# A four-layer graph network: the first encoder scores made by column pieces inside layer 0's tail

## What was changed

The first four tiles of head 0 in encoder order (`EARLY`, source tiles 0 to 3) are made by ScalarE in three column pieces, of 768, 384 and 204 columns. The first two pieces are issued inside layer 0's tail, the third when `frow` is complete. So that their slots are free, the exponentials of layer 0 hold 18 slots (in `rinv`, `gb` and `ga`) where they held 26, and the order of ScalarE's, VectorE's and TensorE's work in layer 0 is changed to fit. The score row of head 1 is made and copied in the tail as well, in PSUM banks 0 to 2, in place of two stretches of filler matmuls (`keep_clock`), and the calls that made it at the start of the encoder go away. The node degrees (11 small matmuls and four small VectorE operations) move from between the two halves of the encoder's elu to just ahead of the encoder's MLP, with the wait for them. Parts of the diff that only declare semaphores, shift a count or drop the old calls are left out.

```diff
@@ -197,7 +198,7 @@
         LN_GROUPS = (GROUPS, PASSES, GROUPS, GROUPS)
         LN_BASE = tuple(sum(len(g) for g in LN_GROUPS[:k]) for k in range(4))
 
-        MISC = [("frow", hd, c) for hd in range(1, H) for c in range(NC)]
+        MISC = [("frow", hd, c) for hd in range(2, H) for c in range(NC)]
         ER = -(-T // 4)
 
         NPS = len(PASSES)
...
@@ -227,15 +228,20 @@
                 return n
             return 2 * T + KEPT.index(n) if n in KEPT else None
         SW = 3 * P
-        HELD, LEAD = 26, 4
+        HELD, LEAD = 18, 4
 
         def e0_slot(n):
 
-            k = n % HELD
-            if k < 14:
-                return ring[:, k * SW:(k + 1) * SW]
-            buf, m = (rinv, gb)[(k - 14) // 6], (k - 14) % 6
+            buf, m = (rinv, gb, ga)[n % HELD // 6], n % 6
             return buf[:, m // 3 * NP + m % 3 * SW:m // 3 * NP + (m % 3 + 1) * SW]
+
+        EARLY = (0, 1, 4, 5)
+        MADE_ENC = tuple(n for n in range(NE) if n not in EARLY)
+
+        def early_piece(k):
+
+            a = (0, 2, 3)[k] * SW
+            return a, ((2, 3)[k] * SW if k < 2 else W) - a
 
         def arg_slot(n):
...
@@ -475,6 +481,8 @@
                     act.wait_ge(tile_arg, n + 1)
                     if n >= HELD:
                         act.wait_ge(tile_used, n - HELD + 1)
+                    elif n == 12:
+                        act.wait_ge(xb_mm, T)
                     act.activation(e0_slot(n)[:, 0:w], arg_slot(n)[:, 0:w], ACT.Exp, bias=srt[:, j:j + 1],
                                    scale=-1.0).then_inc(tile_exp, 1)
...
@@ -511,56 +519,82 @@
             cast(10)
             act.wait_ge(scores_ready, 1)
             act.wait_ge(cast_dve, CD)
+            def early(n, k):
+
+                hd, j = ORDER[n]
+                a, w = early_piece(k)
+                e = enc_slot(n)[:, a:a + w]
+                act.activation(e, frow[:, a:a + w], ACT.Tanh, bias=f2[:, j:j + 1], scale=0.5).then_inc(early_tanh, 1)
+                act.wait_ge(early_tanh, len(EARLY) * k + EARLY.index(n) + 1)
+                done = act.activation(e, e, ACT.Exp, scale=0.5)
+                if k == 2:
+                    done.then_inc(tile_exp, 1)
+
             score_exps(0, 8)
             copy_aggregate(0)
-            score_exps(8, 14)
+            score_exps(8, 12)
             copy_aggregate(1)
-            score_exps(14, 19)
             copy_aggregate(2)
             act.wait_ge(xb_added, 2 * T)
             act.activation(gates, gates, ACT.Tanh, scale=0.5).then_inc(gate_tanh, 1)
             act.wait_ge(gate_attn, 1)
-            for t in range(T):
+            for t in range(3):
                 act.activation(xb[:, t * D:(t + 1) * D], xb[:, t * D:(t + 1) * D], ACT.Copy,
                                scale=attn[:, t + T:t + T + 1]).then_inc(xb_scaled, 1)
-            score_exps(19, 23)
+            score_exps(12, 16)
+            for t in range(3, T):
+                act.activation(xb[:, t * D:(t + 1) * D], xb[:, t * D:(t + 1) * D], ACT.Copy,
+                               scale=attn[:, t + T:t + T + 1]).then_inc(xb_scaled, 1)
+            score_exps(16, 23)
             mix_tanh(0)
-            score_exps(23, 26)
+            score_exps(23, 27)
             norm_apply(1, groups=(0,))
-            score_exps(26, 28)
+            score_exps(27, 31)
             copy_pass(0)
-            score_exps(28, 31)
+            score_exps(31, 34)
+            mix_tanh(1)
+            score_exps(34, 35)
             copy_frow0(0)
-            mix_tanh(1)
-            score_exps(31, 34)
+            score_exps(35, 37)
             norm_apply(1, groups=(1,))
-            score_exps(34, 38)
+            score_exps(37, 42)
             copy_pass(1)
-            score_exps(38, 41)
+            score_exps(42, N0)
             copy_frow0(1)
-            score_exps(41, 42)
+            act.wait_ge(f2_copied, 2)
+            act.wait_ge(frow_ready, 2)
+            early(0, 0)
             mix_tanh(2)
-            score_exps(42, N0)
+            early(1, 0)
+            early(4, 0)
+            early(5, 0)
             norm_apply(1, groups=(2,))
             copy_pass(2)
             mix_tanh(3)
             copy_frow0(2)
+            act.wait_ge(frow_ready, 3)
+            early(0, 1)
+            early(1, 1)
             norm_apply(1, groups=(3,))
             copy_pass(3)
+            early(4, 1)
             copy_frow0(3)
+            early(5, 1)
 
             def enc_tanh(n):
 
                 hd, j = ORDER[n]
-                if n >= 3:
+                if n >= 6:
                     act.wait_ge(tile_exp, BE + n - 2)
-                act.wait_ge(frow_ready, NPS + NC * hd)
+                if hd == 1:
+                    act.wait_ge(frow1_ready, NC)
+                act.wait_ge(frow_ready, NPS + NC * max(hd - 1, 0))
                 act.activation(tt[:, (n % 3) * W:(n % 3 + 1) * W], frow[:, hd * W:(hd + 1) * W], ACT.Tanh,
                                bias=f2[:, hd * T + j:hd * T + j + 1], scale=0.5).then_inc(tile_tanh, 1)
 
             def enc_exp(n):
 
-                act.wait_ge(tile_tanh, n + 1)
+                act.wait_ge(tile_tanh, MADE_ENC.index(n) + 1)
                 if n >= 8:
                     act.wait_ge(tile_used, BE + freed(n - 8))
                     act.wait_ge(ring_saved, BE + n - 7)
...
@@ -582,8 +616,17 @@
 
             act.wait_ge(f2_copied, NPS)
             act.wait_ge(tile_used, BE)
-            enc_tanh(0)
-            for n in range(NE):
+            act.wait_ge(frow_ready, NPS)
+            early(0, 2)
+            early(1, 2)
+            enc_tanh(2)
+            enc_tanh(3)
+            enc_exp(2)
+            enc_exp(3)
+            early(4, 2)
+            early(5, 2)
+            enc_tanh(6)
+            for n in range(6, NE):
                 if n + 1 < NE:
                     enc_tanh(n + 1)
                 enc_exp(n)
...
@@ -883,11 +926,10 @@
             copy_aggregate(0)
             masks(6, 10)
             add_bias(0, 4)
-            masks(10, 13)
+            masks(10, 12)
             copy_aggregate(1)
-            masks(13, 16)
+            add_bias(4, 8)
             link(dve.tensor_scalar(x[:, :], x[:, :], 0.5, None, ALU.add))
-            add_bias(4, 8)
             copy_aggregate(2)
             add_bias(8, T)
             dve.wait_ge(gate_tanh, 1)
...
@@ -905,31 +947,37 @@
                 note(dve.tensor_scalar(ncol[:, a:a + F], cv[:, i], -1.0, None, ALU.mult))
                 link(dve.tensor_scalar(ncol[:, a + F:a + 2 * F], cv[:, i], -1.0, -1.0, ALU.mult, ALU.add))
             dve.sem_inc(ncol_ready, 1)
-            masks(16, 21)
+            def copy_frow1(c):
+
+                a, n = CH[c]
+                dve.wait_ge(frow1_mm, c + 1)
+                dve.tensor_copy(frow[:, W + a:W + a + n], ps[:, c, 0:n]).then_inc(frow1_ready, 1)
+
+            masks(12, 21)
             mix_pass(0)
-            masks(21, 23)
+            masks(21, 25)
             update_pass(0)
-            masks(23, 29)
+            masks(25, 31)
             mix_pass(1)
-            masks(29, 31)
+            masks(31, 33)
+            update_pass(1)
             copy_f2(0)
-            update_pass(1)
-            masks(31, 39)
+            masks(33, N0)
+            copy_f2(1)
             mix_pass(2)
-            masks(39, 40)
-            copy_f2(1)
-            masks(40, 41)
             update_pass(2)
-            masks(41, N0)
             mix_pass(3)
             copy_f2(2)
             update_pass(3)
+            copy_frow1(0)
+            copy_frow1(1)
             copy_f2(3)
+            copy_frow1(2)
 
             def degrees():
 
                 dve.wait_ge(deg_mm, 1)
-                link(dve.tensor_scalar(dmax, ps[:, 7, 384:384 + T], 1.0, None, ALU.max))
+                link(dve.tensor_scalar(dmax, ps[:, 2, 384:384 + T], 1.0, None, ALU.max))
                 link(dve.reciprocal(dinv, dmax))
                 note(dve.tensor_scalar(deg1, dmax, 1.0, None, ALU.add))
                 link(dve.tensor_scalar(ndeg1, dmax, -1.0, -1.0, ALU.mult, ALU.add))
...
@@ -952,7 +1000,7 @@
                 for c, (a, n) in enumerate(CH):
                     b = misc("frow", hd, c)
                     dve.tensor_copy(frow[:, hd * W + a:hd * W + a + n], ps[:, b, 0:n]).then_inc(frow_ready, 1)
-                    dve.wait_ge(frow_ready, NPS + NC * (hd - 1) + c + 1)
+                    dve.wait_ge(frow_ready, NPS + NC * (hd - 2) + c + 1)
                     dve.sem_inc(misc_read, 1)
 
             def mask_range(n0, n1):
...
@@ -1118,7 +1165,9 @@
                 scale(1, c)
                 dve.wait_ge(scaled, NC + c + 1)
                 part_stats(1, c, gb)
-            batch_coefs(0, 1, E_G, E_B)
+            batch_var(1)
+            degrees()
+            batch_cols(0, 1, E_G, E_B)
             for c in range(NC):
                 affine_part(0, 1, c, gb, gb)
             dec_masks(0, 1)
...
@@ -1423,6 +1471,12 @@
                 last.then_inc(f2_mm, 1)
```

(38 more changed lines are left out.)

## What the kernel has to compute

```python
h = jnp.maximum(_layernorm(x), 0.0)
x = x + L0(h, adj)             # e = where(adj, exp(-leaky_relu(s_left_i + s_right_j)), 0); (e @ h) / sum(e); gates; sigmoid
X = jnp.maximum(_layernorm(x), 0.0)
# layer 1, four heads hd of 64 features
Xw = einsum("hnd,hde->hne", Xh, W)
f1, f2 = Xw @ V[:, 0], Xw @ V[:, 1]
sig = sigmoid(f1[:, :, None] + f2[:, None, :])
att = softmax over the neighbours of sig    # local and long-range patterns are the same adj here
Xa = att @ Xw
Xn = batchnorm(Xa) ; emb = batchnorm(elu(Xn @ Wm.T + bm) + Xn)      # encoder
Y = att @ emb, per head, then W.T, elu, and a second such block       # decoder
# layers 2 and 3 follow; layer 2 uses deg = max(sum(adj != 0), 1)
```

## The kernel as it stood

| | before |
|---|---|
| time, median of 3 executions | 534.52 us (533.3 to 534.93) |
| the profiled execution, its own time | 536.28 us |
| its span | 534.4 us |
| mean granted TensorE clock | 0.959 |
| busy, TensorE matmul | 478.9 us (90%) |
| busy, VectorE | 344.8 us (65%) |
| busy, ScalarE | 291.7 us (55%) |
| line 558 (tanh of the encoder and decoder scores), 44 | 62.0 us |
| ScalarE busy, 120 to 130 us of the span | 3.57 us |
| ScalarE busy, 140 to 180 us of the span | 40.00 us |
| TensorE busy, 140 to 145 and 145 to 150 us | 1.97 and 2.25 us |

### One profiled run, no edit

The page is one execution under the profiler, slowest core; times in us unless marked ns, Lnnn a source line. Parts: engine busy times, 40 slices in busy tenths (PEclk is TensorE's granted clock), DMA queues, the critical chain, the costliest instruction groups (busy, mean ns, idle before and its releaser), DMA issues.

```text
span 534.4 us, 6748 instructions
## 1 busy us (share of the span) xinstructions
PE 478.9 (90%) x2481; PEld 290.3 (54%) x2481; DVE 344.8 (65%) x728; ACT 291.7 (55%) x384; POOL 24.0 (4%) x53
## 2 busy tenths in 40 slices
PE   3999899998597997999896999996789989999996
PEld 2845688887232332333453343356346867677784
DVE  6767568664466778888788774668836765362443
ACT  4773253353899899997386888262421342222221
POOL 3000001001000000000000000000110110000000
PEclk9999999999878898999997999998599999999998
DMA  8940000000233333532801978500000000000001
GB/s 296 411 163 0 1 1 0 2 0 0 85 124 158 156 158 152 213 149 119 282 25 38 325 240 292 200 0 0 2 0 2 0 1 0 2 31 0 31 0 46
DMA packets 15658, 49.49 MB, mean 93 GB/s; under 512 B 2370, under 2 KB 7436, under 8 KB 15628
## 3 DMA queue, kind: packets, MB, share of 16 engines
q1 hardware_dynamic: 15628, 49.09, 24.7%
HBM read 29.64 MB, written 19.44 MB: 92 GB/s over the span
## 4 chain that ended last, share of the span: by engine, by line
PE 62%; DVE 16%; issue 7%; ACT 7%; DMA 4%; POOL 2%; SPq 0%; DVEq 0%; ACTq 0%
PE ps L1810 9%; PE ps L1395 9%; PE ps L1676 8%; PE ps L1341 7%; PE ps L1796 6%; PE ps L1553 6%; PE ps L1370 4%; PE ps L1720 3%; PE ps L1562 3%; ACT sb_tt L558 3%; DMA sb_ring<-spill 1%; DVE sb_ga L1109 1%; DVE sb_bnst L1023 1%; DMA sb_wt<-in_mats 1%; ACT sb_h L446 1%
## 5 line engine op out<-in xcount | busy, mean ns | idle before, releaser
L558 ACT ACTIVATE sb_tt<-sb_frow,sb_f 128x1356 f32<-128x1356 f32 x44 | 62.0, 1412 | 0.1
L1810 PE MATMUL ps<-sb_shared,sb_ring 128*128 128x257 f32 (+1 forms) x242 | 59.7, 383 | 2.3 <-DVE sb_ring L1235 2.3
L668 ACT ACTIVATE sb_ring<-ps 128x384 f32<-128x384 f32 (+1 forms) x44 | 19.9, 452 | 64.9 <-PE ps L1796 64.9
L1553 PE MATMUL ps<-sb_ring,sb_h 128*64 128x512 f32 (+1 forms) x144 | 49.1, 631 | 5.9 <-DVE sb_ring L963 5.9
L1676 PE MATMUL ps<-sb_shared,sb_h 128*64 128x512 f32 x132 | 51.9, 549 | 2.1 <-DMA sb_shared<-spill 1.0
L1676 PE MATMUL ps<-sb_ring,sb_h 128*64 128x512 f32 x132 | 52.0, 550 | 0.0
L1235 DVE SCALAR_TENSOR_TENSOR sb_ring<-sb_adj_t,sb_epsv,sb_ring 128x384 f32<-128x384 f16 (+1 forms) x44 | 24.7, 570 | 41.7 <-ACT sb_ring L668 41.7
L446 ACT ACTIVATE sb_h<-sb_x,sb_nmr,sb_rstd 128x256 f32<-128x256 f32 x44 | 23.6, 589 | 49.0 <-POOL sb_nmr L403 49.0
L1810 PEld LDWEIGHTS ps<-sb_shared,sb_ring 128*128 128x128 f32 (+1 forms) x242 | 43.0, 186 | 10.3 <-issue 3.0
L1796 PE MATMUL ps<-sb_shared 128*128 128x384 f16 (+1 forms) x264 | 44.2, 307 | 1.2 <-ACT sb_shared L660 1.2
L963 DVE TENSOR_TENSOR sb_ring<-sb_ring,sb_adj_t 128x1356 f32<-128x1356 f32 x24 | 37.1, 1568 | 10.0 <-ACT sb_ring L567 9.7
(11 more groups left out here) (196 smaller groups left out, 835.5 us busy)
## 6 DMA issues: line engine op xcount, KB each, us to landing
sb_shared<-spill SPq DMA_DIRECT2D x22, 678.0 KB, 5.5
spill<-sb_shared SPq DMA_DIRECT2D x15, 678.0 KB, 3.1
spill<-sb_ring SPq DMA_DIRECT2D x11, 678.0 KB, 3.2
sb_ring<-in_adj_t SPq DMA_DIRECT2D x4, 678.0 KB, 9.1
sb_ring<-spill SPq DMA_DIRECT2D x4, 678.0 KB, 7.2
sb_tt<-in_adj_t SPq DMA_DIRECT2D x3, 678.0 KB, 13.3
sb_rinv<-in_adj_t SPq DMA_DIRECT2D x2, 678.0 KB, 16.3
sb_gb<-in_adj_t SPq DMA_DIRECT2D x2, 678.0 KB, 18.6
```

What stands on the lines that cost most here:

```text
L558: act.activation(tt[:, (n % 3) * W:(n % 3 + 1) * W], frow[:, hd * W:(hd + 1) * W], ACT.Tanh, bias=f2[:, hd * T + j:hd * T + j + 1], scale= ...
L1553: pe.matmul(ps[b * DH:(b + 1) * DH, c, 0:w], h[:, j * D + hd * DH:j * D + (hd + 1) * DH], enc_slot(n)[:, a:a + w], start=start, stop=stop)
L1810: last = pe.matmul(ps[0:rows_, pass_banks(p) + k, 0:D + 1], ring[:, j * SW + k * P:j * SW + k * P + rows_], h3[:, j * H0:j * H0 + D + 1], ...
```

## A guess before measuring

The prediction took ScalarE to bound the kernel where the change acts, at the encoder's start. From 534.5 us, less 6.0 for the tiles, plus 0.5 for the tail, less 0.4 for the degrees: 528.6 us, range 526.0 to 532.0 us.

## On the chip

Run time went down by 1.5%.

| | before | after |
|---|---|---|
| time, median of 4 executions | 533.99 us (533.3 to 534.93) | 526.44 us (526.21 to 528.58) |
| the profiled execution, its own time | 536.28 us | 526.61 us |
| its span | 534.4 us | 524.6 us |
| busy, ScalarE | 291.7 us | 295.1 us |
| busy, TensorE matmul | 478.9 us | 474.1 us |

The ratio of the times is 0.9853, with a 95% interval of 0.9824 to 0.9882: the kernel is 7.6 us faster at the median, and 6.3 to 9.4 us by the interval. The profiled executions stand 9.8 us apart in span, because the one of before was 2.3 us above its median. What is read from the two traces has to be cut up by places, so that this scatter is seen apart from the change.

What follows compares the result with a forecast made beforehand.

Steps and rivals of the forecast that it cites:

- the main term: Start of the encoder: ScalarE sets the pace, so four tiles made mostly in the tail shift the encoder 6.0 us earlier.
- the one of the degree operations: End of the encoder: moving the node degrees takes them out of the chain, worth 0.5 us at most.
- the loss counted in the tail: Layer 0's tail: pieces delay pass 2 by about 1 us, the last pass mixes earlier; 0.5 us lost.
- The 0.1 us at the batch norm: Ahead of the encoder's MLP: the moved degree operations add a little time at the batch norm.
- The strongest way to the other side: Tail and encoder start: passes slip 4 us, lower TensorE clock costs 4 us more: 537 us; slower by over 0.3%: 0.04.
- The decoder's loads: Decoder: part of the gain could be lost waiting for tiles read back from memory; no size given.

## Afterwards

### Why the prediction was right or wrong

The forecast was 528.6 us with 526.0 to 532.0 us, and faster at 0.88. Measured were 526.44 us, so direction and range held, the range by 0.4 us. The sum was 5.9 us and 7.6 us were measured; the main term held, the one of the degree operations was far too small, the loss counted in the tail wasn't there, and a gain in TensorE's clock wasn't foreseen. All three errors made the forecast too slow. Between the traces the start of the long run of 60 decoder matmuls moved by 9.2 us, which from 534.5 us would have been 525.3 us and outside the range; that the medians show less is in part luck.

**Main cause: ScalarE's backlog at the start of the encoder.** The step was that ScalarE sets the pace there, one tile in 2.54 us, so that four tiles made mostly inside the tail move the whole encoder by about 6.0 us (10.2 us less 3.3 us of last pieces less 0.9 us of one late piece). It held. Eight instructions at the 0.46 us that the prediction names are 3.7 us, not 3.3 us; the four last pieces took 0.76 us each, 3.0 us in all, and the late one held ScalarE for another 1.0 us, so that 4.0 us are left of 10.2 us. From the last copy of the score row `frow` to the twelfth tile's exponential it took 32.0 us before and 26.9 us after: 6.2 us less of work, and 1.0 us of it given back in a wait before the ninth exponential. With the pieces alone undone the kernel took 532.39 us, and its encoder MLP started 6.06 us later than with them, of which 5.07 us stood already at the twelfth exponential; with two tiles in pieces in place of four it took 530.37 us, and the MLP started 3.51 us later. Other pairs of traces give less: the kernel with neither pieces nor moved degrees reached the pair copy ahead of the MLP 5.31 us later than the changed kernel on the same chip, and the MLP 4.74 us later than the kernel on another chip that had the pieces and the degrees in their old place. So the pieces are worth 4.7 to 6.1 us, and they are the larger part of the 7.6 us.

**The degrees: the step that failed.** The prediction priced them at 0.5 us at most, from the short VectorE operation of 0.24 us that stood in the chain, and set 0.1 us against it. In the traces they are worth 2.4 us: from the encoder's MLP to the long run of decoder matmuls it took 27.74 to 27.75 us in all three kernels that had them in the old place (among them the kernel before, and the changed kernel with them alone put back, 528.58 us), and 25.38 to 25.39 us in all five traces with them in the new one (among them the kernel before with them alone moved, 532.30 us). VectorE sets the pace there, and the price has two parts. The four operations took 0.85 us of its time. And they made it wait for 1.5 us: the transposes of the embedding waited for them and began 3.58 us after the affine's start, behind the affine, a mask of 1.57 us and the degrees, where they begin after 0.60 us now; ScalarE copied the transposed tiles later, made the next exponential behind the copies, and VectorE's next mask waited for it. The 0.1 us at the batch norm is there: from the pair copy to the MLP it takes 67.52 or 67.53 us with the degrees in the old place and 67.60 to 67.63 us in the new one. The Trainium skill's page "PSUM — Partial Sum Buffer", section "Engine vs sequencer instructions", calls the queues of ScalarE, VectorE and GpSimdE strict FIFO. The trace agrees: the degrees ran only behind the mask, and the exponential only behind the copies.

**The tail: a loss was counted, and none is there.** Counted were 0.5 us lost, since 5.0 us of pieces were to go into a gap of 3.58 us ahead of the norm of the third of the four passes. The gap was overrun: that norm starts 2.1 us later than without the pieces (123.10 and 121.04 us), and the last norm 1.6 us later (131.62 and 130.04 us). But the new order of the tail had given more than that: without the pieces the last norm starts 2.5 us earlier than the 132.51 us of before. Net, the last copy of `frow` ends at 136.07 us for 136.95 us. In the second trace of the changed kernel it ends at 137.00 us, so one kernel scatters by as much: the tail gained 0 to 0.9 us. The twelfth exponential ends at 162.96 and 162.92 us all the same in the two. What is left of the change with pieces and degrees undone was 1.2 us faster than before (0.2 to 2.2 us); which part of the rearrangement brings that was not tried.

**TensorE's clock: lower in the tail, higher behind it.** The strongest way to the other side had both last passes slip by 4 us and TensorE start the encoder at a lower clock for 4 us more. The passes didn't slip against the kernel before, but the clock did fall: 0.55 was granted from 135 to 140 us where it had been 1.00 with the filler matmuls. The clock was 0.50 from 145 to 150 us in the kernel before too, so this isn't the fillers' absence alone. The encoder's first set of value matmuls took 7.24 us, next to 4.70 us for a later one, and ScalarE then stood idle for 1.0 us ahead of its ninth exponential. The profile names no releaser for that wait. In the code the ninth tile takes the slot of the first, once that set has used it and it is saved; that TensorE ended these matmuls at 151.40 and 151.36 us in the two traces of the changed kernel, and the exponential started at 154.00 and 153.97 us, fits it, but isn't proof. Behind the twelfth exponential the clock worked the other way: from there to the pair copy it took 34.7 to 35.1 us in four traces, all with fewer than four tiles in pieces, and 33.7 to 33.8 us in the three traces with four. From 170 to 175 us the granted clock was 0.50 before and 1.00 after. So about 1 us of the gain is TensorE's, which the prediction hadn't counted. The kernel before with the degrees alone moved had the short stretch as well (33.7 us, clock 0.66), so the pieces aren't the only way to it.

**The decoder's loads: no loss.** The prediction thought that part could be lost there. The loads began with the first slot that came free, at 281.03 us for 291.15 us, 10.1 us earlier, and the stretch from the long run to the decoder's MLP took 41.5 us in five of the eight traces; it took 42.2 to 43.2 us in the others, with waits for loads. The changed kernel is among both (42.2 and 41.5 us), so at least that difference is one between executions.

**What doesn't add up.** By the traces the pieces and the degrees together are worth 7.0 to 8.3 us; on the one chip where they were undone together it is 7.6 us by the traces and 7.0 us in medians. The medians of single steps are looser. Against the kernel before of its own chip, the changed kernel stands at 0.9853 and 0.9843, the one without pieces at 0.9928 and the one with the degrees put back at 0.9862: that is 4.0 to 4.5 us for the pieces and 0.5 to 1.0 us for the degrees, and by the intervals of the ratios an estimate for either is uncertain by about 2 us. The scatter of the clock before the pair copy and of the loads behind the long run, about 1 us each, is as large as what is missing, and it isn't settled further.

### What to carry to other kernels

When one engine sets the pace of a stage, look for the idle time it has in the stage before, and cut its work by the part of the input that is ready early; the last part should be the smallest, as it is all that is left behind the point where the stages meet. Price a small operation that another engine waits for by its own time and by what the wait sets off: read from the profile how long the waiting engine had been idle and since when its real input was there, and follow what waits behind it until the engine that sets the pace. And compare traces at a few fixed places: some stretches (from the MLP to the long run, from the pair copy to the MLP) agreed within 0.03 us between kernels that have the same work there, where executions of one kernel differed by up to 4 us. Stretches that hold a change of TensorE's clock or a wait for a load still scattered, by 1 us or more.

### What the runs showed of the hardware

**The same program at two clocks.** The kernel without the pieces and the kernel with neither pieces nor moved degrees give TensorE the same work up to the copy of the first head pair. Their windows (columns as above) and chains at the last pass of the tail, first of the one without the pieces:

```profile
125.00:130.00 5.00, 3.94 (x18) 2.37 (x18) 3.34 (x13) 1.08 (x2) 0.89 (x2) 1.00 0.00 0
130.00:135.00 5.00, 3.07 (x13) 2.67 (x14) 0.33 (x2) 1.75 (x4) 0.00 (x1) 0.65 0.00 0
```

```profile
132.81 1.87 PE ps L1370 x8
134.68 0.89 PE ps L1453 x2
```

then of the one with neither:

```profile
125.00:130.00 5.00, 4.69 (x18) 2.68 (x18) 3.16 (x13) 1.38 (x3) 0.63 (x1) 0.76 0.00 0
130.00:135.00 5.00, 3.58 (x17) 1.98 (x16) 0.87 (x2) 2.12 (x6) 0.26 (x2) 0.84 0.01 3
```

```profile
132.92 1.06 PE ps L1369 x8
133.98 0.46 PE ps L1452 x2
```

The same ten matmuls took 2.76 us in one and 1.52 us in the other. In one the clock fell after 130 us (1.00, then 0.65), in the other before (0.76, then 0.84), and by the matmuls' times it was back for the last pass. That, and not their edits, is where the 0.8 us between the two at the pair copy (202.79 and 201.96 us) begins. In both the granted clock was 0.50 from 135 to 150 us, that is 1.2 of 2.4 GHz. TensorE was busy for 1.67 and 0.45 us of the 5 us from 135 us, and for 1.94 us of the next 5 us, while it waited for the first masked tiles. The Trainium skill, page "TensorE: Matmul & The Clock Gate", section "What's actually happening", says that the idle state is the throttled one, at 1.2 GHz, and that activity lifts it; the traces agree.

**What cutting costs ScalarE.** A tanh took 0.45, 0.60, 0.92 and 1.41 us on 204, 384, 768 and 1356 columns, an exponential 0.37, 0.52, 0.84 and 1.32 us. From the first and the last of them that is 0.83 ns a column and a fixed 0.28 and 0.20 us. So three pieces cost 0.56 us more than one tanh and 0.41 us more than one exponential, and ScalarE is busy for 3.4 us more in all, mostly in time that it had idle. The difference of 0.08 to 0.09 us goes with the bias and not with the function: the exponentials of layer 0 (line 486), which take a bias column as the tanh does, took 0.45 and 0.60 us on 204 and 384 columns, as the tanh did, and the encoder's have none. The Trainium skill's page "VectorE: DVE Perf Modes", section "The TRN2 errata — SBUF-src ops pay a fixed extra latency per instruction", gives ScalarE 224 cycles plus one a column (where no perf mode divides them) at 1.2 GHz from SBUF to SBUF. By that an estimate for 204 and 1356 columns is 0.36 and 1.32 us, which the exponentials' 0.37 and 1.32 us agree with, while the operations with a bias column take some 0.09 us more.
